# Two attention layers and a mixture of experts on one core: the later batches' preparation put into the one list of steps, loads waited for separately, maxima allowed two groups ahead

## The chip, the cores and the metric

The kernel runs on one core of a Trainium2 chip. The metric is the device time of one execution in microseconds (us). Three runs of the kernel before gave 1730.03, 1732.39 and 1735.74 us; the median is 1732.39. Smaller is better.

Engine names as in the profile: PE is TensorE (PEld its weight loads), DVE VectorE, ACT ScalarE, POOL GpSimd, SP SyncE, which here only issues DMAs (SPq is its queue).

## The reference, cut to what matters

Two blocks on x of shape (4, 1024, 128), each with a layernorm before, a layernorm after and a residual. The first is causal attention with 16 heads whose keys and values come from a latent of 32 columns; the second is causal attention with 16 heads of 8 columns and rotary angles, then a router that sends each token to 2 of 8 experts.

```
# first block, h = layernorm(x)
q = einsum('bld,dhk->blhk', h, Wq);  lat = einsum('bld,dc->blc', h, Wkv_down)
k, v = (einsum('blc,chk->blhk', lat, W) for W in (Wk_up, Wv_up))
a = softmax(where(causal, einsum('bqhd,bkhd->bhqk', q, k) / 8, -inf))
x = x + layernorm(einsum('bqhd,hdo->bqo', einsum('bhqk,bkhd->bqhd', a, v), Wout))
# second block, h = layernorm(x), h1 = layernorm(h)
q, k, v = split(h1 @ Wqkv);  q, k = rope(q), rope(k)
y = h + softmax(where(causal, q k^T / sqrt(8), -1e9)) v @ Wproj
gates = softmax(layernorm(y) @ Wgate);  top 2 of 8, capacity 1024 per expert
x = x + layernorm(y + sum_e gate_e * (gelu(in_e @ W1_e + b1_e) @ W2_e + b2_e))
```

## The kernel before, in words

Wq and Wk_up are multiplied into one matrix (absorbed_q), Wv_up and Wout into another (absorbed_o), so the first attention works on the 32 latent columns. For each batch the kernel needs, before any of its scores: the layernorm of x on DVE (xn), its transpose (xn_t, by PE, copied out of PSUM by ACT), the latent turned on its side in two parts (latent, 96 rows, high part copied by ACT and low part subtracted by DVE) and the latent in rows (latent_rows). The function latents(b, n) on PE makes these, three PSUM tiles for each batch.

Heads are handled in groups of 4. There are 32 groups: 0 to 15 are the first attention (4 batches of 4 groups, "stage 1"), 16 to 31 the second ("stage 2"). A group passes through these steps:

- "queries" (stage 1): two 128x512 products on PE into a PSUM tile, split by DVE into a high and a low part (q_high, q_low), then 12 DMAs of SP into stack, a ring of 3 slots. In stage 2 the step is "load", 15 DMAs of SP from DRAM scratch.
- "max": 24 items. PE makes scores into one of two PSUM tiles (tile_ps, L1107), DVE takes each row's maximum (L1490). After the last, "parts" and "rows" put the maxima into two rows that SP stores beside the queries (L794).
- "score": PE makes the transposed scores less the maximum in one of two banks of score_ps (three in stage 2; L1129), ACT takes the exponential (L930), POOL masks the diagonal block (L709).
- "values" and, in stage 1, "sums": PE multiplies the exponentials by the latent (L1147) and by ones (L1156).

Behind every fourth group of stage 1 comes a chain for the batch (project, two norms, h, qkv, rotate, qk), behind every fourth of stage 2 another (turn, project, norm, router). Stage 2 is followed by the experts.

A class Plan makes one list of steps when the kernel is built, and every engine goes through this list in order, taking its own part of each step; semaphores join them. So the order on PE, DVE, ACT and SP is fixed, and a step that waits holds all that stands behind it on its engine. The plan keeps times for each engine from a table of costs; choices() says which steps may come next. A max item of group g may come when g is at most one above the group whose scores are being placed, and when its load is due; score 0 of a group may come when its rows are due.

What stands outside the list in the kernel before: the preparation of all four batches. PE waits for all twelve weight DMAs (L1009, w_loaded), makes the absorbed matrices, does latents(0, 4), then queries of group 0, and then, at the step "others", latents for batches 1, 2 and 3 in a row, ahead of the queries of group 1 and all maxima. DVE does the norms of batches 0 and 1 ahead of the list and those of 2 and 3 at "others".

## Time and profile before

| | us |
|---|---|
| median of three runs | 1732.39 |
| the profiled execution | 1742.4 |
| its span | 1740.7 |
| PE busy | 1535.4 (88%) |
| DVE busy | 1168.3 (67%) |
| ACT busy | 798.4 (46%) |
| POOL busy | 356.5 (20%) |

The span is the stretch from the first to the last instruction of the profiled execution. A row of windows gives each engine's busy time in that stretch with its number of instructions, the granted TensorE clock (1.00 is full speed), the DMA engines' share and GB/s. In the trace the first maximum on DVE starts at 79.65 us, the first score at 116.49, the first values of stage 2 at 896.9, the last at 1493; the experts fill the stretch from about 1560 to 1685.

### The profile page before, as it was taken

What the parts mean: (1) busy time and instruction counts of PE and PEld (TensorE: products, weight loads), DVE (VectorE), ACT (ScalarE), POOL (GpSimd) and SP (SyncE); (2) the same over time, 40 slices, a digit from 0 to 9 for tenths busy, and PEclk for the clock granted to TensorE, in tenths of its full rate; (3) what the DMA queues carried; (4) which work ended last, traced back from release to release, by engine and by line L of the source; (5) the groups of instructions that cost most, each with busy time, mean ns of one, the idle gap of its engine ahead of it and who ended that gap; (6) DMA issues with size and microseconds to landing.
All of it is one profiled execution on the core that took longest, in us unless ns stands there. A gap on an engine that the chain in (4) does not pass through costs nothing.

```text
span 1740.7 us, 27955 instructions
## 1 busy us (share of the span) xinstructions
PE 1535.4 (88%) x9809; PEld 893.0 (51%) x9809; DVE 1168.3 (67%) x3500; ACT 798.4 (46%) x1605; POOL 356.5 (20%) x469
## 2 busy tenths in 40 slices
PE   4889999999999999999999999999999999529960
PEld 3544555555555455545555455555555555318850
DVE  3575666777667676787666888887887885324426
ACT  1115455354544545364554665556546456203322
POOL 1001111012111021013221122124113213234552
PEclk9569999999999999999998999899979989759985
DMA  3220111211211021120100106111000100023424
GB/s 85 61 49 7 43 28 38 50 38 38 86 38 34 18 86 38 37 50 21 69 25 20 32 21 266 32 27 40 20 20 29 43 4 5 10 61 81 135 73 122
DMA packets 69412, 86.24 MB, mean 50 GB/s; under 512 B 12826, under 2 KB 54953, under 8 KB 68760
## 3 DMA queue, kind: packets, MB, share of 16 engines
q1 hardware_dynamic: 65176, 79.14, 17.3%
q0 software_dynamic: 4096, 5.32, 1.0%
q8 instruction: 78, 1.28, 0.3%
q14 instruction: 62, 0.51, 0.1%
HBM read 31.76 MB, written 29.49 MB: 35 GB/s over the span
## 4 chain that ended last, share of the span: by engine, by line
PE 73%; DVE 12%; issue 6%; ACT 6%; DMA 1%; POOL 1%; SPq 1%; POOLq 0%; DVEq 0%; ACTq 0%
PE score_ps L1129 17%; PE tile_ps L1107 17%; PE value_ps L1147 16%; DVE tile_ps L1490 7%; PE score_ps L1156 7%; PE tile_ps L1318 3%; ACT probs L930 2%; PE score_ps L1308 2%; PE tile_ps L1092 2%; PE tile_ps L1184 2%; PE tile_ps L1166 1%; DVE max_of L1490 1%; PE score_ps L1203 1%; ACT hidden L995 1%; PE tile_ps L1046 1%
## 5 line engine op out<-in xcount | busy, mean ns | idle before, releaser
L1490 DVE CUSTOM_DVE_ANT_0 tile_ps<-tile_ps,late_key 128x128 f32<-128x128 f32 (+7 forms) x1024 | 758.1, 781 | 272.0 <-PE tile_ps L1107 265.2
L930 ACT ACTIVATE probs<-score_ps 128x512 f32<-128x512 f32 (+2 forms) x1280 | 644.6, 557 | 536.0 <-PE score_ps L1129 525.3
L709 POOL TENSOR_SCALAR_AFFINE_SELECT probs<-probs 128x512 f32<-128x512 f32 x256 | 162.3, 635 | 1000.2 <-ACT probs L930 999.2
L1129 PE MATMUL score_ps<-stack,latent 98*128 98x512 f32 (+2 forms) x768 | 252.5, 393 | 12.6 <-ACT probs L930 8.1
L1107 PE MATMUL tile_ps<-stack,q_all 96*128 96x512 f32 (+2 forms) x768 | 238.6, 401 | 17.2 <-DVE max_of L1490 14.4
L1107 PE MATMUL tile_ps<-latent,stack 96*128 96x512 f32 (+2 forms) x768 | 231.5, 395 | 15.2 <-DVE max_of L1490 9.3
L1129 PE MATMUL score_ps<-q_all,stack 104*128 104x512 f32 (+2 forms) x768 | 225.8, 386 | 1.5 <-DMA q_all<-max_rows 0.8
L1107 PEld LDWEIGHTS tile_ps<-stack,q_all 96*128 96x128 f32 x768 | 133.6, 204 | 131.1 <-DVE max_of L1490 87.4
L1129 PEld LDWEIGHTS score_ps<-stack,latent 98*128 98x128 f32 x768 | 130.5, 189 | 116.8 <-issue 49.2
L1107 PEld LDWEIGHTS tile_ps<-latent,stack 96*128 96x128 f32 x768 | 127.5, 199 | 115.8 <-DVE max_of L1490 85.9
L1129 PEld LDWEIGHTS score_ps<-q_all,stack 104*128 104x128 f32 x768 | 135.9, 202 | 78.6 <-ACT probs L930 55.0
L1147 PE MATMUL value_ps<-probs,latent_rows 128*32 128x512 f32 (+3 forms) x1536 | 163.7, 498 | 1.1 <-ACT attended L886 0.2
L1147 PE MATMUL value_ps<-probs,x_rows 128*9 128x512 f32 (+3 forms) x1536 | 162.5, 500 | 1.9 <-POOL probs L709 1.4
L1156 PE MATMUL score_ps<-probs,ones 128*32 128x512 f32 (+3 forms) x1536 | 158.9, 486 | 0.0
L1490 DVE DVE_READ_ACCUMULATOR2_ANT max_of<- 128x1 f32 x1024 | 145.0, 142 | 0.0
L1156 PEld LDWEIGHTS score_ps<-probs,ones 128*32 128x32 f32 x1536 | 49.3, 110 | 75.2 <-issue 69.7
L731 POOL DMA_INDIRECT token_out<-expert_out,out_at x64 | 62.3, 974 | 75.1 <-DVE expert_out L1732 57.2
L995 ACT ACTIVATE hidden<-score_ps,b 128x512 f32<-128x512 f32 x64 | 43.6, 688 | 65.8 <-PE score_ps L1308 65.7
L678 POOL DMA_INDIRECT slots_in<-attended,late x64 | 63.0, 985 | 49.4 <-issue 49.4
L713 POOL COPY wide_inv<-turn_inv 128x512 f32<-128x512 f32 x32 | 22.2, 694 | 201.5 <-DVE turn_inv L1512 201.5
L1318 PE MATMUL tile_ps<-w,hidden 128*128 128x128 f32 x512 | 59.6, 275 | 0.0
L1318 PEld LDWEIGHTS tile_ps<-w,hidden 128*128 128x128 f32 x512 | 59.0, 192 | 0.7
(176 smaller groups left out, 1211.1 us busy)
## 6 DMA issues: line engine op xcount, KB each, us to landing
stack<-q_high SPq DMA_DIRECT2D x128, 128.0 KB
stack<-q_low SPq DMA_DIRECT2D x64, 128.0 KB
q_all<-q_scratch SPq DMA_DIRECT2D x48, 128.0 KB
stack<-k_scratch SPq DMA_DIRECT2D x192, 32.0 KB
expert_in<-slots_in SPq DMA_DIRECT2D x8, 520.0 KB, 5.7
q_scratch<-products SPq DMA_DIRECT2D x8, 512.0 KB, 3.5
slots_in<-attended SPq DMA_DIRECT2D x2, 2048.0 KB, 8.7
token_out<-attended SPq DMA_DIRECT2D x2, 2048.0 KB, 18.2
```

The lines of the kernel that those rows point to most:

```text
L678: pool.indirect_dma_start(out=slots_in, out_offset=bass.IndirectOffsetOnAxis(ap=put_at[:, k, m:m + 1], axis=0), in_=rows_to[:, k, m, :], i ...
L709: pool.affine_select(out=part, in_=part, compare_op=ALU.is_ge, fill=0.0, base=0, pattern=[[0, GROUP], [1, P]], channel_multiplier=-1).then ...
L731: pool.indirect_dma_start(out=token_out, out_offset=bass.IndirectOffsetOnAxis(ap=out_at[:, e, m:m + 1], axis=0), in_=expert_out[:, e % 2, ...
L930: act.activation(out, scores, ACT.Exp, scale=KDIM ** -0.5 if s.g < FIRST2 else HD2 ** -0.5).then_inc(probs_ready, 1)
L995: act.activation(hidden[:, c, f, :], score_ps[:, unit % 2, :], ACT.Gelu, bias=b1[:, e, f:f + 1]).then_inc(hid_done, 1)
L1092: last = pe.matmul(tile[:, BANK * c:BANK * (c + 1)], absorbed_q[:, head:head + P], xn_t[:, at:at + BANK], start=True, stop=True)
L1107: last = pe.matmul(tile[:, col:col + wide], queries_of(s.g, h, STACK, slice(P * qb, P * (qb + 1))), keys_of(s.g, h, STACK, slice(k0, k0 + ...
L1129: last = pe.matmul(bank[:, at:at + BANK - start], keys_of(s.g, h + k, ROWS2, slice(P * kb, P * (kb + 1))), queries_of(s.g, h + k, ROWS2, s ...
L1147: last = pe.matmul(value_ps[LATENT * h:LATENT * h + (LATENT if s.g < FIRST2 else HD2 + 1), off:], v, probs[:, GROUP * (quad % PROBS) + h, ...
L1156: last = pe.matmul(sum_ps[LATENT * h:LATENT * (h + 1), off:], ones[:, 0:LATENT], probs[:, GROUP * ((QUADS * s.g + s.what) % PROBS) + h, off:],
L1318: last = pe.matmul(tile_ps[:, 1, BANK * c + P * m:BANK * c + P * (m + 1)], hidden[:, c, f, P * m:P * (m + 1)], w2[:, e % 2, f, :], start=f ...
L1490: ins = dve.tensor_tensor_reduce(row, row, late_key[:, SEQ - keys:], 1.0, MASKED, ALU.add, ALU.max, max_of[:, h, qb:qb + 1])
```

## The change

Four things are changed.

1. The DMAs of the weights are waited for one by one: Wq, Wk_up and Wv_up (first_w) by the first transposes, Wout (wout_in, now issued behind batch 1's x) by the absorbed_o product, the down weights (down_in) by the first latent, the other five (w_loaded, now 5 DMAs) by the steps that use them.
2. latents() is gone. The head of the kernel makes the absorbed_q product and the transpose of batch 0 alone. The rest are steps of the list: "early norm" (batches 2 and 3), "early" turn (two halves), latent and rows. The turn and rows go through the banks of score_ps, with a copy by ACT; the latent goes through a tile and both its parts are made by DVE. They are one chain that the plan places like the other chains. The queries of a batch wait for its turn, the maxima of a batch's groups for its latent.
3. A max item may be placed up to two groups above the group of the scores (AHEAD), its last item only when the rows of the group before are due.
4. The plan takes 6000 ns in place of 2500 for the time from the issue to the landing of a stage 1 load; group 1's queries are placed when group 0's load is due.

```diff
+AHEAD = 2
+def early_steps(b):
+    steps = [("early norm", what[:2]) for _, what in norm_pieces(0)] if b >= 2 else []
+    if b:
+        steps += [("early", ("turn", half)) for half in range(CHUNKS)]
+    return steps + [("early", ("latent", 0)), ("early", ("rows", 0))]
...
-            self.loaded[g] = self.sp + 2500
+            self.loaded[g] = self.sp + 6000
...
-        if g < ALL and g <= score_g + 1 and g in self.loaded:
+        known = g >= FIRST2 or ("early", g // GROUPS, ("rows", 0)) in self.passed
+        known = known and (self.item % len(self.items) < len(self.items) - 1 or g == 0 or g - 1 in self.rows_in)
+        if g < ALL and g <= score_g + AHEAD and g in self.loaded and known:
...
-        for g in range(2):
-            self.special.append((0, "queries", g, None))
-            self.do_special(-1)
-            if g == 0:
-                self.add("others", 0, None)
+        self.special.append((0, "queries", 0, None))
+        self.do_special(-1)
+        self.add("others", 0, None)
+        self.special.append((self.loaded[0], "queries", 1, None))
+        for b in range(BATCH):
+            self.follow(b, early_steps(b), self.pe)
...
             pe.wait_ge(consts, 8)
-            pe.wait_ge(w_loaded, 16 * 12)
+            pe.wait_ge(first_w, 16 * 3)
...
+            def early(s):
+                (name, half), b = s.what, s.g
+                if name == "turn":
+                    pe.wait_ge(normed, SB * (b + 1))
+                    bank = bank_at(s)
+                    for m in range(CB):
+                        last = pe.transpose(bank[:, P * m:P * (m + 1)], xn[:, SB * b + CB * half + m, :], ident[:])
+                    last.then_inc(scores_ready, 1)
+                    return
...
+            def latent_parts(s):
+                tile, at, low = tile_at(s), slice(SEQ * s.g, SEQ * (s.g + 1)), slice(LATENT, 2 * LATENT)
+                dve.tensor_copy(latent[0:STACK, at], tile[0:STACK, :]).then_inc(high_ready, 1)
+                highs += 1
+                dve.wait_ge(high_ready, highs)
+                dve.tensor_tensor(latent[low, at], tile[low, :], latent[low, at].bitcast(F32), ALU.subtract).then_inc(tile_done, 1)
```

The next two blocks show the head of PE's queue, before and after. tile_ps and score_ps are PSUM, ident with xn is the transpose of a batch, down the down weights, absorbed_q the queries' weights, L1107 (after: L1149) the scores for the maxima.

```order
L1031 MATMUL tile_ps<-attended,probs 32x128 x16
L1040 MATMUL tile_ps<-ident,xn 128x128 x8
L1046 MATMUL tile_ps<-xn_t,down 96x512 x2
L1052 MATMUL tile_ps<-down,xn_t 128x32 x8
L1092 MATMUL tile_ps<-xn_t,absorbed_q 128x512 x2
L1040 MATMUL tile_ps<-ident,xn 128x128 x8
L1046 MATMUL tile_ps<-xn_t,down 96x512 x2
L1052 MATMUL tile_ps<-down,xn_t 128x32 x8
L1040 MATMUL tile_ps<-ident,xn 128x128 x8
L1046 MATMUL tile_ps<-xn_t,down 96x512 x2
L1052 MATMUL tile_ps<-down,xn_t 128x32 x8
L1040 MATMUL tile_ps<-ident,xn 128x128 x8
```

The same place after the change:

```order
L1054 MATMUL tile_ps<-ident,xn 128x128 x8
L1132 MATMUL tile_ps<-xn_t,absorbed_q 128x512 x2
L1092 MATMUL score_ps<-attended,probs 32x128 x16
L1113 MATMUL tile_ps<-xn_t,down 96x512 x2
L1120 MATMUL score_ps<-down,xn_t 128x32 x8
L1103 MATMUL score_ps<-ident,xn 128x128 x8
L1113 MATMUL tile_ps<-xn_t,down 96x512 x2
L1120 MATMUL score_ps<-down,xn_t 128x32 x8
L1132 MATMUL tile_ps<-xn_t,absorbed_q 128x512 x2
L1149 MATMUL tile_ps<-latent,stack 128x256 x8
L1149 MATMUL tile_ps<-latent,stack 128x384 x4
```

The queries of group 0 (L1132) now stand ahead of absorbed_o and of batch 0's latent; batch 1 alone is prepared ahead of the maxima. Batch 2 comes among the maxima of group 0 (behind 17 of 24 items), batch 3 among the scores of group 0.

On DVE the norm of batch 2 begins ahead of the maxima of group 0 and goes on between them (after the change; L1531 is the maximum, stats to rstd the norm's pieces, q_high and q_low the split of group 1's queries):

```order
L1408 BN_AGGR mean_var<-stats 128x2 x8
L1412 TENSOR_SCALAR var_eps<-mean_var 128x8
L1508 CAST q_high<-tile_ps 128x1024
L1511 TENSOR_TENSOR q_low<-tile_ps,q_high 128x1024
L1531 ISA tile_ps,max_of<-tile_ps,late_key 128x128
L1531 ISA max_of 128x1
L1531 ISA tile_ps,max_of<-tile_ps,late_key 128x128
L1531 ISA max_of 128x1
L1417 TENSOR_SCALAR newton<-var_eps 128x8
L1531 ISA tile_ps,max_of<-tile_ps,late_key 128x128
```

In the kernel before the whole norms of batches 2 and 3 stand ahead of the split of group 1's queries.

The last place is on PE, later in stage 1, where the queries of group 3 (before) and group 4 (after) are followed by their neighbours. Before:

```order
L1092 MATMUL tile_ps<-xn_t,absorbed_q 128x512 x2
L1129 MATMUL score_ps<-stack,latent 128x256 x4
L1166 MATMUL tile_ps<-ident,sum_inv 128x128 x4
L1147 MATMUL value_ps<-probs,latent_rows 32x384 x4
L1156 MATMUL score_ps<-probs,ones 32x384 x4
L1129 MATMUL score_ps<-stack,latent 128x256 x4
L1107 MATMUL tile_ps<-latent,stack 128x512 x2
L1129 MATMUL score_ps<-stack,latent 128x512 x2
```

After:

```order
L1132 MATMUL tile_ps<-xn_t,absorbed_q 128x512 x2
L1171 MATMUL score_ps<-stack,latent 128x512 x2
L1208 MATMUL tile_ps<-ident,sum_inv 128x128 x4
L1189 MATMUL value_ps<-probs,latent_rows 32x256 x4
L1198 MATMUL score_ps<-probs,ones 32x256 x4
L1171 MATMUL score_ps<-stack,latent 128x512 x2
L1189 MATMUL value_ps<-probs,latent_rows 32x128 x4
L1198 MATMUL score_ps<-probs,ones 32x128 x4
```

Before, maxima of the group before the loaded one go on behind the queries (L1107); after, no maxima stand there until the new group's own, 23 rows further on.

Counted in the list: at the first score of a group the maxima stood 0.08 or 0.17 of a group beyond the needed ones in all of groups 1 to 16 before, and 0.5 to 0.83 after (0.75 at group 16). Between a group's queries or load and its first max item stood 4 to 24 other max items before (17 or more in most groups), and 0 or 6 in groups 4 to 15, 3 to 24 in groups 16 to 30 and 1 in group 31 after. In seven groups of stage 2 (17, 19, 21, 25, 26, 29 and 30) nothing but 4 to 8 max items stood between a group's rows and its first score before; after it is five groups (19, 21, 25, 28 and 29) with 3 to 10.

## Rows read from the trace of the kernel before

**Rows 1.** The profile page, busy time and share of each engine.
```profile
PE 1535.4 (88%) x9809; PEld 893.0 (51%) x9809; DVE 1168.3 (67%) x3500; ACT 798.4 (46%) x1605; POOL 356.5 (20%) x469
```
**Rows 2.** The page's chain that ended last, shares by engine.
```profile
PE 73%; DVE 12%; issue 6%; ACT 6%; DMA 1%; POOL 1%; SPq 1%; POOLq 0%; DVEq 0%; ACTq 0%
```
**Rows 3.** Windows of 40 us: busy time of each engine, clock, DMA.
```profile
80.00:120.00 40.00, 32.74 (x69) 17.11 (x70) 32.81 (x92) 1.08 (x2) 0.00 (x0) 0.54 0.19 41
...
920.00:960.00 40.00, 35.49 (x210) 22.82 (x210) 27.06 (x106) 13.83 (x28) 3.48 (x6) 0.86 0.07 22
...
1080.00:1120.00 40.00, 36.71 (x214) 21.57 (x214) 35.64 (x125) 19.81 (x40) 5.06 (x8) 0.87 0.08 23
...
1280.00:1320.00 40.00, 39.45 (x214) 23.70 (x214) 29.09 (x101) 21.87 (x45) 7.00 (x10) 0.83 0.02 4
...
1360.00:1400.00 40.00, 36.94 (x205) 21.87 (x204) 33.61 (x112) 17.65 (x36) 5.03 (x7) 0.87 0.09 24
```
**Rows 4.** Timeline, 0 to 60 us: start, us, engine, line, operation.
```profile
2.39 0.42 SPq L750 DMA_DIRECT2D attended<-in_wv  x1
...
9.74 2.14 DVE L1387 TENSOR_SCALAR xn<-x_rows,mean_var,rstd 128x128 f32<-128x128 f32 x8
...
17.67 1.94 PE L1012 MATMUL tile_ps<-ident,attended 128*128 128x128 f32 x8 [17.67 <-DMA gain<-in_ln_b]
...
25.70 1.93 PE L1031 MATMUL tile_ps<-attended,probs 64*32 64x128 f32 x32
...
37.33 3.67 PE L1092 MATMUL tile_ps<-xn_t,absorbed_q 128*128 128x512 f32 x4 [1.07 <-ACT latent_rows L886]
...
42.40 1.23 DVE L1479 TENSOR_TENSOR q_low<-tile_ps,q_high 128x1024 fp32r<-128x1024 f32 x1
...
43.71 1.25 SPq L765 DMA_DIRECT2D stack<-q_high  x2
...
52.27 1.64 DVE L1360 BATCH_NORM_STATS2 stats<-x_rows 128x6 f32<-128x128 f32 x8
...
53.00 1.95 PE L1040 MATMUL tile_ps<-ident,xn 128*128 128x128 f32 x8
...
56.06 3.73 PE L1046 MATMUL tile_ps<-xn_t,down 128*96 128x512 f32 x4 [1.11 <-ACT xn_t L886]
...
57.16 2.13 DVE L1387 TENSOR_SCALAR xn<-x_rows,mean_var,rstd 128x128 f32<-128x128 f32 x8
```
**Rows 5.** Timeline, 60 to 126 us.
```profile
69.44 3.46 PE L1052 MATMUL tile_ps<-down,xn_t 128*128 128x32 f32 x16
...
79.65 0.29 DVE L1490 CUSTOM_DVE_ANT_0 tile_ps<-tile_ps,late_key 128x128 f32<-128x128 f32 x1
...
111.88 0.29 DVE L1508 CAST max_rows<-tile_ps 128x128 fp32r<-128x128 f32 x1
...
116.49 0.63 PE L1129 MATMUL score_ps<-stack,latent 98*128 98x512 f32 x2
```
**Rows 6.** DMA issues of the page's kind: KB each, median us to landing.
```profile
attended<-in_wv SPq DMA_DIRECT2D x1, 128.0 KB, 5.2
```
**Rows 7.** A window of 1 us, columns as in rows 3.
```profile
53.00:54.00 1.00, 1.00 (x6) 1.00 (x7) 0.92 (x5) 0.38 (x1) 0.00 (x0) 0.50 0.00 0
```
**Rows 8.** Timeline, 558 to 575 us, PE.
```profile
565.54 1.07 PE L1147 MATMUL value_ps<-probs,latent_rows 128*32 128x512 f32 x8
...
567.40 0.96 PE L1107 MATMUL tile_ps<-latent,stack 96*128 96x512 f32 x4
```
**Rows 9.** L1092, all its executions: ns min/median/max.
```profile
L1092 PE MATMUL tile_ps<-xn_t,absorbed_q x64: 589/593/1220, 37.3 to 756.9; 128*128 128x512 f32 x64
```
**Rows 10.** Chain of waits, 160 to 880 us, by line.
```profile
by line: PE score_ps L1129 18.5%; PE value_ps L1147 18.4%; PE tile_ps L1107 17.3%; PE score_ps L1156 15.1%; DVE tile_ps L1490 5.4%; ACT probs L930 4.2%; issue 3.7%; PE tile_ps L1184 3.2%; PE tile_ps L1092 2.8%; PE score_ps L1203 1.9%; PE ti
```
**Rows 11.** Groups of DVE instructions, 880 to 1490 us.
```profile
L1490 DVE CUSTOM_DVE_ANT_0 tile_ps<-tile_ps,late_key 128x1024 f32<-128x1024 f32 (+3 forms) x481 | 357.7, 780 | 88.2 <-PE tile_ps L1107 84.0 <-issue 0.7 <-DVE late L1659 0.3
L1490 DVE DVE_READ_ACCUMULATOR2_ANT max_of<- 128x1 f32 x481 | 68.1, 142 | 0.0
```

168 lines of the change are left out of this document (93 added, 75 removed).

## The prediction

> **What bounds the kernel now.** I read the page's busy times first: PE is busy for 1535.4 us of 1740.7 (88%) and DVE for 1168.3 (67%) [rows 1], and PE has 73% of the chain that ended last [rows 2]. That is an average over stages, so I went through the windows of 40 us, and then through the timeline of the head. The reader is to see three stages.
>
> The head, 0 to 116 us, is not bound by any engine's whole work. PE does nothing until 17.67 us, because it waits for the last of twelve weight DMAs (it is put down to gain<-in_ln_b), although the last of its own three, Wv, was issued at 2.39 to 2.81 and such a DMA lands 5.2 us later [rows 4, 6]: at 8.0 us. Then come absorbed matrices, batch 0's latent, queries of group 0 (37.33), the preparation of batches 1 to 3 in a row (the transposes of batch 2 at 53.00, latent rows of batch 3 at 69.44), and only at 79.65 DVE's first maximum [rows 4, 5]. Group 0's load had landed by 53 us, when the DMA share is 0.00 again [rows 7]: maxima could have started more than 20 us earlier. From 80 to 120 us PE and DVE are both busy for about 32.8 of 40 us and the granted clock is 0.54, so mostly the 1.2 GHz level [rows 3]; the first score comes at 116.49 [rows 5].
>
> Stage 1 (to 896.9, 48 us for a group) is PE's. In its chain, from 160 to 880 us, L1129, L1147, L1107 and L1156 on PE make up 69% and the maxima on DVE 5.4% [rows 10]. Stage 2 (to 1493, 37 us for a group) has no sums on PE, and DVE with norms and router beside the maxima gets near. Its poorest windows, 920 to 960, 1080 to 1120, 1280 to 1320 and 1360 to 1400, have a clock of 0.83 to 0.87, and in the three of them with most idle time PE is busy for only 35.5 to 36.9 us while ACT has fallen to 14 to 20 [rows 3]: PE is held at maxima, the scores wait for them. These are places where only maxima stand between a group's rows and its first score.
>
> **The change part by part**, against the profiled execution's 1742.4 us, which is 10 us above the median; differences are carried over to the median unscaled.
>
> *Separate waits.* PE starts at 8.0 in place of 17.67 us: 9.7 us. Is something late next? The transposes, Wq x Wk and their copies take from 17.67 to 25.70, so 8.0 us [rows 4]; they end at 16.0. The norm of batch 0 is done at 9.74 + 2.14 = 11.9 [rows 4], hidden. The transpose of x (1.95) and its copy (1.1, from transposes to latent at 53.00 + 1.95 and 56.06) lead to queries of group 0 at 19.1.
>
> *absorbed_o and batch 0's latent behind the queries.* That is what brings the queries from 37.33 to 19.1 [rows 4], 18.2 us with the above. The split then ends at 19.1 + 6.3 = 25.4 (before: 37.33 to 43.63 [rows 4]); DVE's norm of batch 1 is long over. Load of group 0: 43.71 to 53 before, 9.3 us, so it lands at 34.8.
>
> *Batch 1 ahead, batches 2 and 3 moved.* Between queries 0 and queries 1 PE now has absorbed_o (1.93), latent and rows of batch 0 (3.73 + 3.46), and transposes, latent and rows of batch 1 (1.95 + 0.6 for the copy + 3.73 + 3.46) [rows 4, 5]: 18.9 us, all at the slow level. Queries 0 end at 22.8, so queries 1 run from 41.7 to 45.4 and their split ends at 47.9. The load at 34.8 is hidden by this. DVE's own work, two latents of 2.46 us (twice the 1.23 of q_low) and the first pieces of norm 2, fits beside it. DVE's first maximum comes at 47.9 in place of 79.65: 31.8 us earlier.
>
> *Group 0's maxima with batch 2 among them.* Before, from the first maximum to the maxima's rows: 111.88 - 79.65 = 32.2 us [rows 5]. Now DVE has besides: a norm takes 59.29 - 52.27 = 7.0 us [rows 4], of which 2.5 are done; 4.5 are left, with a latent (2.46) and the first pieces of norm 3 (2.3): 9.3. PE has besides 1.95 + 3.73 + 3.46 = 9.1. If these lay fully beside each other and beside idle time it would cost 4 us; one after the other 18. Both engines are busy for 82% there [rows 3], so neither is cover for long; I take 11, near the dearer engine's 9.3. Three max items fewer stand ahead of the rows (-2.6, of which 1.2 come back on PE later). The first score is at 116.49 - 31.8 + 11 - 2.6 = 93.1.
>
> *Batch 3 among scores.* PE's bound region takes its transposes, latent and rows. The slow level's 9.1 us is the upper bound; a 512-column product has a median of 593 ns against 1220 for the slowest ones of the head [rows 9], which gives 4.5. I take 4. Head in all: -23.4 + 1.2 + 4 = -18; bounds -30 and -8.
>
> *Maxima two ahead.* The lead at the start of stage 2 grows by 0.75 - 0.17 = 0.58 of a group. For stage 1 that is more PE work: L1107 has 17.3% of 720 us over 15 groups, 8.3 us each [rows 10], so +5. Stage 2 is relieved of it. If PE alone bounds it, it gives back the 5. If DVE does, an item's maxima cost (357.7 + 68.1) / 481 = 0.885 us, 32 in a group are 28.3, and 0.58 of it is 16.4 [rows 11]. Beside that, stretches of maxima alone fall from seven to five. The four windows with a clock of 0.83 to 0.87 lose (0.14 + 0.13 + 0.17 + 0.13) x 40 = 23 us of full clock, and idle PE time there is 4.5 + 3.3 + 0.6 + 3.1 = 11.5 [rows 3]; at best 34 comes back. I take 20, near DVE's 16.4, as ACT's low share in these windows says that scores wait for maxima.
>
> *The load ahead of its maxima.* With two ahead a load is used soon after it lands. It takes 2.5 + 9.3 = 11.8 us from the end of the queries. In group 4, 12 scores, 6 values and sums and some turns stand in between; one full pair is 567.40 - 565.54 = 1.86 us [rows 8], six of these widths are 4.5 full ones, 8.4, with the scores (about 3) and turns (1.6) 13: 1 us over. PE stands in order, so where DVE is behind, all of PE's queue waits. Bounds 0 and 3 us for each of 27 groups (80); I take +4 in all, since the one place worked out is covered.
>
> In the sum: -18 + 5 - 20 + 4 = -29. The profiled execution would be 1713, the median **1703 us**.
>
> A rule that speaks against the change: in windows of low PE activity the trace shows the granted clock fall (0.54 from 80 to 120, 0.83 to 0.87 in the poor windows of stage 2) [rows 3]. The Trainium skill, "TensorE: Matmul & The Clock Gate", section "HAM oscillation — how this bites in real kernels", says that a kernel which runs short bursts of products between waits for DMAs is thrown back to the half rate at each of them. By that rule every load that comes late costs a slow stretch on top of the wait; this gives the third rival below its second part. No row here shows such a wait, the trace before has none of them in stages 1 and 2.
>
> **The rivals.**
>
> *Only the head gains.* Two ahead moves maxima, stage 2 is bound by PE, and the 5 us come back and no more: -18 + 4 = -14, so 1718. For it: PE is busy for 39.45 of 40 us even in a poor window (1280). Against: ACT's idle time there.
>
> *The stalls of stage 2 go for good.* Head -18, stage 1 +5, stage 2 -34, loads 0: -47, 1685. For it: the lead is never below what is needed for long. Against: five stretches of maxima alone are left, and DVE's work is the same in sum.
>
> *Slower: loads late.* Place: PE's queue at each group's first max item, behind the queries or load. The first item waits for stack_in with everything behind it. At x us for each of 27 groups it costs 27x; with a slow stretch behind each wait, of which half is lost (some 3 us long, 1.5 lost), 27(x + 1.5). It beats the gain of 33 from x = 1.2 without and at once with slow clocks. At x = 1 with slow clocks: +67 - 33, 1766; without them 1726. For it: group 31's load has one max item and no score ahead of it, groups 6, 10 and 14 one score and the projections. Against: 13 us of cover in group 4, and that the DMA queue is idle.
>
> *It doesn't move.* Batch 2's norm, latent and rows make group 0's maxima last 18 us longer and not 11, and stage 2's gain is 0: -8 or less, about 1728.
>
> **How the numbers follow.** Forecast (1692 to 1712) 0.50; only the head 0.20; stalls gone 0.13; no move 0.07; slower 0.10. A measurement of this kernel can tell 0.3%, about 5 us, from no change. Faster: 0.50 + 0.20 + 0.13 = 0.83, with the slow end of "only the head" near the bound, less 0.01: 0.82. Same: 0.07 + 0.01 = 0.08. Slower: 0.10. The range holds the forecast, the head alone and most of "stalls gone": 1680 to 1729; it leaves the slow rival and the tail out.
>
> **What would show it.** PE's first transpose at about 8 us, queries of group 0 at 19, DVE's first maximum at 48, the rows of group 0 at 88 and the first score at 93. If the first maximum is right and the score late, the mixture of maxima and batch 2 is what I mis-sized. The first values of stage 2 would come at 896.9 - 18 + 5 + 4 = 888, the last at about 1464. In the poor windows of stage 2, clock and ACT should rise. Waits of L1149 for a DMA of stack would show the loads' rival. It would be wrong if stage 1 takes over 10 us longer than before from first score to last value, or if stage 2 keeps its 596 us.

## The result and the profile after

| | before | after |
|---|---|---|
| median | 1732.39 us (5 runs, 1729.29 to 1735.74) | 1715.49 us (5 runs, 1713.47 to 1719.44) |
| ratio after/before | | 0.9881, 95% interval 0.9856 to 0.9906 |
| profiled execution | 1742.4 | 1713.47 |
| its span | 1740.7 | 1711.7 |

The change is 17 us faster by the medians and 29 us by the two profiled executions, of which the one before was 10 us above its median and the one after 2 us below. By the ratio it is 20.6 us; the quotient of the two medians is 0.9902, at the edge of the interval. In the 54 runs of the kernel before that were timed beside the experiments its medians were 1736.9, 1735.9 and 1736.5 us, so the five here lie low and the ratio is the better measure. The stages below come from the profiled executions, so their sum is the 29; the ratios of the experiments are what decides between versions.

Three marks cut the span: the first product of the values (L1147 before, L1189 after), the first one of stage 2, and the last.

| us | before | after | difference | forecast |
|---|---|---|---|---|
| start to first values | 122.9 | 89.6 | -33.3 | -23.4 (to the first score) |
| stage 1, first values to first values of stage 2 | 774.0 | 798.6 | +24.6 | +14 |
| stage 2, first to last values | 596.4 | 577.5 | -18.9 | -20 |
| last values to end | 247.4 | 246.0 | -1.4 | 0 |

To the first score, which is what the -23.4 was for, the profile has 82.79 - 116.49 = -33.7. The first values of stage 2 come at 888.2 (888 was forecast) and the last at 1465.7 (1464).

The timeline of the head after, in the places of [rows 4] and [rows 5] (start, us, engine, line, operation):

```profile
7.97 1.94 PE L1037 MATMUL tile_ps<-ident,attended 128*128 128x128 f32 x8 [7.97 <-DMA attended<-in_wv]
...
19.09 3.61 PE L1132 MATMUL tile_ps<-xn_t,absorbed_q 128*128 128x512 f32 x4 [1.11 <-ACT xn_t L904]
...
22.62 1.08 PE L1092 MATMUL score_ps<-attended,probs 64*32 64x128 f32 x32
...
23.63 1.96 PE L1113 MATMUL tile_ps<-xn_t,down 128*96 128x512 f32 x4
...
36.88 3.23 PE L1132 MATMUL tile_ps<-xn_t,absorbed_q 128*128 128x512 f32 x4
...
42.56 0.29 DVE L1531 CUSTOM_DVE_ANT_0 tile_ps<-tile_ps,late_key 128x128 f32<-128x128 f32 x1
...
78.59 0.29 DVE L1549 CAST max_rows<-tile_ps 128x128 fp32r<-128x128 f32 x1
...
82.79 1.05 PE L1171 MATMUL score_ps<-stack,latent 98*128 98x512 f32 x2
```

PE starts when Wv has landed, at 7.97 where 8.0 was forecast, and runs the queries of group 0 at 19.09 (19.1). From there it is faster than forecast: absorbed_o takes 1.08 us, batch 0's latent 1.96 and its rows 1.97, which were priced at 1.93, 3.73 and 3.46. The first maximum is at 42.56 (47.9), the rows at 78.59 (88), the first score at 82.79 (93).

Windows of 40 us after (columns as in [rows 3]):

```profile
40.00:80.00 40.00, 30.43 (x84) 16.84 (x83) 35.75 (x120) 1.58 (x3) 0.00 (x0) 0.62 0.18 40
...
280.00:320.00 40.00, 36.32 (x263) 22.86 (x253) 24.50 (x75) 13.75 (x27) 3.16 (x5) 0.96 0.19 41
...
480.00:520.00 40.00, 36.33 (x257) 23.59 (x261) 23.84 (x68) 13.84 (x27) 3.16 (x5) 0.96 0.19 41
...
680.00:720.00 40.00, 36.34 (x265) 23.12 (x263) 24.68 (x69) 14.46 (x28) 3.16 (x5) 0.96 0.19 41
...
1360.00:1400.00 40.00, 32.34 (x196) 19.04 (x195) 30.90 (x108) 17.87 (x37) 4.41 (x7) 0.83 0.08 22
```

In the maxima of group 0 (40 to 80) DVE is busy for 35.75 of 40 us, up from 32.81 in [rows 3]: with batch 2's work among them this stretch is DVE's. Stage 1 has three new poor windows, one for each projection inside it, with PE at 36.3 and ACT at 13.8 to 14.5. Each of the three has a little of the half clock level (0.96; 0.73 from 300 to 305 us). Of the four poor windows of stage 2 in [rows 3], the places 920, 1080 and 1280 now have a clock of 1.00, and ACT is busy for 24 to 28 us there. A poor stretch is left from 1320 to 1400, with clocks of 0.87 and 0.83 and PE at only 32.34 in its second half.

One of the three, on PE and then on SP:

```profile
293.92 0.95 PE L1171 MATMUL score_ps<-stack,latent 98*128 98x512 f32 x2
294.70 1.88 PE L1132 MATMUL tile_ps<-xn_t,absorbed_q 128*128 128x512 f32 x4
296.42 0.60 PE L1208 MATMUL tile_ps<-ident,sum_inv 128*128 128x128 f32 x4
299.25 0.30 PE L1156 MATMUL tile_ps<-ident,max_parts 128*128 128x128 f32 x1 [2.23 <-DVE q_low L1511]
300.00 0.65 PE L1216 MATMUL tile_ps<-ident,wide_inv 128*128 128x128 f32 x4 [0.45 <-POOL wide_inv L730]
301.44 4.80 PE L1226 MATMUL tile_ps<-absorbed_o,attended 128*128 128x128 f32 x26 [0.78 <-DVE attended L1558]
```

```profile
299.13 1.16 SPq L783 DMA_DIRECT2D stack<-q_high  x2
```

The values of group 4 may not go on before the projection, so the scores have run into the three slots of probs; the maxima of group 5 are all done, and those of group 6, which the limit of two groups would allow, wait for a load whose first DMA is issued at 299.13 (the ring has three slots, so it can't come before group 3 is through). So the rows step, which waits 2.23 us for DVE's split of the queries, stands at the head of PE's queue with nothing beside it. Before, maxima lay in this place.

PE's longest waits between the first scores and the end of stage 2, whose windows run from 130 to 870 us and from 880 to 1475 us:

```profile
PE tile_ps L1156 <- DVE q_low L1511: 6.7, 3, 2.2
PE tile_ps L1149 <- DVE max_of L1531: 5.8, 21, 0.5
```

```profile
PE tile_ps L1149 <- DVE max_of L1531: 11.4, 17, 1.8
PE tile_ps L1149 <- DMA stack<-k_scratch: 3.5, 1, 3.5
```

No wait for a load shows in stage 1, and one of 3.5 us in stage 2 (group 31, the one that has a single max item ahead of it).

The time from the first values of a group to those of the next, in us, read from the traces (g4 is group 4):

| | g0 | g1 | g2 | g3 | g4 | g5 | g6 | g7 | g12 | g13 | g14 | g15 | g16 |
|---|---|---|---|---|---|---|---|---|---|---|---|---|---|
| before | 41.8 | 47.7 | 41.6 | 47.7 | 51.4 | 52.3 | 48.0 | 47.8 | 51.4 | 52.4 | 45.3 | 46.4 | 47.7 |
| after | 59.4 | 48.8 | 41.8 | 42.1 | 60.2 | 52.3 | 46.8 | 42.1 | 60.2 | 49.9 | 46.9 | 46.5 | 33.6 |

Group 0 alone takes 17.6 us more. Groups 4, 8 and 12 take 8.8 more, and groups 3, 7 and 11 5.6 to 5.7 less.

### The profile page after: what moved, and what is told of

Read it like the earlier page. It is cut to its first block, busy times and chain, and to the rows that moved or that the text cites. A ratio compares the mean times of both kernels' runs of the same rounds, so it can differ in the third digit from the quotient of the medians.

```text
span 1711.7 us, 27976 instructions
## 1 busy us (share of the span) xinstructions
PE 1513.2 (88%) x9809; PEld 877.2 (51%) x9809; DVE 1174.2 (69%) x3504; ACT 792.3 (46%) x1604; POOL 358.9 (21%) x469
## 4 chain that ended last, share of the span: by engine, by line
PE 75%; DVE 11%; issue 7%; ACT 4%; DMA 1%; POOL 1%; SPq 0%; POOLq 0%; DVEq 0%; ACTq 0%
PE tile_ps L1149 18%; PE score_ps L1171 17%; PE value_ps L1189 17%; PE score_ps L1198 7%; DVE tile_ps L1531 6%; PE tile_ps L1359 3%; PE score_ps L1349 2%; PE tile_ps L1226 2%; PE tile_ps L1132 2%; ACT probs L952 1%; PE tile_ps L1208 1%; PE score_ps L1246 1%; DVE max_of L1531 1%; ACT hidden L1020 1%; PE tile_ps L1216 1%
## 5 line engine op out<-in xcount | busy, mean ns | idle before, releaser
L1531 DVE CUSTOM_DVE_ANT_0 tile_ps<-tile_ps,late_key 128x128 f32<-128x128 f32 (+7 forms) x1024 | 757.6, 780 | 213.3 <-PE tile_ps L1149 206.2
L726 POOL TENSOR_SCALAR_AFFINE_SELECT probs<-probs 128x512 f32<-128x512 f32 x256 | 166.1, 651 | 949.1 <-ACT probs L952 948.8
L1149 PE MATMUL tile_ps<-stack,q_all 96*128 96x512 f32 (+2 forms) x768 | 233.4, 393 | 19.4 <-DVE max_of L1531 12.7
L1149 PE MATMUL tile_ps<-latent,stack 96*128 96x512 f32 (+2 forms) x768 | 233.7, 395 | 16.2 <-DVE max_of L1531 10.8
L1171 PE MATMUL score_ps<-q_all,stack 104*128 104x512 f32 (+2 forms) x768 | 219.2, 376 | 1.4 <-ACT probs L952 1.1
L1149 PEld LDWEIGHTS tile_ps<-stack,q_all 96*128 96x128 f32 x768 | 129.9, 198 | 137.7 <-DVE max_of L1531 89.3
L1149 PEld LDWEIGHTS tile_ps<-latent,stack 96*128 96x128 f32 x768 | 125.9, 196 | 135.0 <-DVE max_of L1531 86.2
L1171 PEld LDWEIGHTS score_ps<-q_all,stack 104*128 104x128 f32 x768 | 131.8, 195 | 67.8 <-ACT probs L952 45.9
L1189 PE MATMUL value_ps<-probs,latent_rows 128*32 128x512 f32 (+3 forms) x1536 | 164.5, 500 | 1.2 <-POOL probs L726 0.6
L1189 PE MATMUL value_ps<-probs,x_rows 128*9 128x512 f32 (+3 forms) x1536 | 161.8, 494 | 1.5 <-ACT sum_inv L904 0.8
L1531 DVE DVE_READ_ACCUMULATOR2_ANT max_of<- 128x1 f32 x1024 | 144.1, 141 | 0.0
L1349 PE MATMUL score_ps<-expert_in_t,w_parts 128*128 128x512 f32 x192 | 54.1, 418 | 5.9 <-DVE expert_in_t L1784 2.7
```

The lines of the kernel that those rows point to most:

```text
L726: pool.affine_select(out=part, in_=part, compare_op=ALU.is_ge, fill=0.0, base=0, pattern=[[0, GROUP], [1, P]], channel_multiplier=-1).then ...
L1149: last = pe.matmul(tile[:, col:col + wide], queries_of(s.g, h, STACK, slice(P * qb, P * (qb + 1))), keys_of(s.g, h, STACK, slice(k0, k0 + ...
L1171: last = pe.matmul(bank[:, at:at + BANK - start], keys_of(s.g, h + k, ROWS2, slice(P * kb, P * (kb + 1))), queries_of(s.g, h + k, ROWS2, s ...
L1189: last = pe.matmul(value_ps[LATENT * h:LATENT * h + (LATENT if s.g < FIRST2 else HD2 + 1), off:], v, probs[:, GROUP * (quad % PROBS) + h, ...
L1349: mm = pe.matmul(score_ps[:, unit % 2, :], w1_parts[:, e % 2, low_w, P * f:P * (f + 1)], expert_in_t[:, e % 2, low_x, BANK * c:BANK * (c + ...
L1531: ins = dve.tensor_tensor_reduce(row, row, late_key[:, SEQ - keys:], 1.0, MASKED, ALU.add, ALU.max, max_of[:, h, qb:qb + 1])
```

## The experiments

All ratios are to the kernel before, timed beside them: e1 to e4 together, then e5 to e8, then e9 to e12. Stage times are of the one profiled execution of each. Where two kernels have the same list in a stretch, the traces show how far such a time moves by itself. The lists of before, e1 and e2 are the same from group 16 on, with 596.4, 591.1 and 591.7 us in stage 2; those of the change, e3, e5 and e8 are too, with 577.5 to 581.5. So 4 to 5 us in stage 2 can't be read as a difference between two kernels. By the traces' records of the granted clock, stage 2 of before has 81.9 us at the half level (1.2 GHz), that of e1 and of e2 64.9.

| kernel | ratio (95%) | first values | stage 1 | stage 2 |
|---|---|---|---|---|
| the change | 0.9881 (0.9856 to 0.9906) | 89.6 | 798.6 | 577.5 |
| e1 separate waits only | 0.9944 (0.9921 to 0.9968) | 110.1 | 775.0 | 591.1 |
| e2 change, one ahead | 0.9838 (0.9807 to 0.9868) | 91.2 | 781.2 | 591.7 |
| e3 before, two ahead | 1.0048 (1.0027 to 1.0070) | 123.4 | 794.2 | 580.4 |
| e4 two ahead from group 14 | 0.9760 (0.9728 to 0.9791) | 90.2 | 801.4 | 558.4 |
| e5 one ahead in 3, 7, 11 | 0.9923 (0.9897 to 0.9949) | 92.2 | 806.1 | 581.5 |
| e6 rows first | 0.9752 (0.9721 to 0.9783) | 87.2 | 788.5 | 570.4 |
| e7 from 14, rows first | 0.9733 (0.9702 to 0.9764) | 90.0 | 781.8 | 565.4 |
| e8 landing 2500 | 0.9958 (0.9930 to 0.9985) | 85.4 | 820.7 | 578.1 |
| e9 from 15, rows first | 0.9801 (0.9774 to 0.9828) | 87.0 | 780.2 | 583.6 |
| e10 two ahead to group 14 | 0.9912 (0.9886 to 0.9938) | 90.2 | 793.5 | 592.6 |
| e11 from 14, rows ranked first | 0.9726 (0.9697 to 0.9756) | 87.2 | 795.3 | 556.5 |
| e12 from 12, rows first | 0.9766 (0.9737 to 0.9794) | 89.0 | 786.7 | 569.9 |

**e1, the separate waits alone in the kernel before.**

```diff
-            pe.wait_ge(w_loaded, 16 * 12)
+            pe.wait_ge(first_w, 16 * 3)
...
+            pe.wait_ge(wout_in, 16)
...
+                pe.wait_ge(down_in, 16 * 3)
```

> The kernel before with the weights waited for one by one (Wout's DMA behind batch 1's x) and nothing else changed. Theory (the head is a serial chain from PE's first transpose, so its start is worth what it is early): PE starts at 8.0 in place of 17.7 us and the whole program is 9.7 us earlier, 1723 us, ratio 0.9945; first maximum on DVE at 70 us. Rival (the start is hidden by DVE's norms or by batch 1's x): under 3 us, ratio over 0.998.

The ratio, 0.9944, is 9.7 us (the interval 5.6 to 13.7): the theory's number. PE's first transpose came at 8.14 us, 9.5 earlier, and the first maximum at 67.2, 12.4 earlier. So by the ratio the start of PE passes to the end nearly whole, and nearly half of the change's 1.2% could be had with this alone.

**e2, the change with one ahead.**

```diff
-AHEAD = 2
+AHEAD = 1
```

> The changed kernel with AHEAD = 1, the rest as changed. Theory A (two ahead costs in stage 1 and gives back more in stage 2, a small gain in sum): stage 1, from the first values to the first values of stage 2, falls from 798.6 to about 780 us, stage 2 grows from 577 to about 595 us; the time is 1712 to 1722, so near the changed kernel's 1715. Rival B (two ahead is what gains): 1735 us or more. Rival C (two ahead only harms): 1700 us or less, with stage 2 at 580 or under.

Stage 1 fell by 17.4 us and stage 2 grew by 14.2, both as theory A had them; but the ratio, 0.9838, is below its range of 0.988 to 0.994, and above rival C's 0.981: two ahead, as the change has it, is no gain. All six runs of e2 (1706.2 to 1713.2 us) are below all five of the change (1713.5 to 1719.4). Against before, groups 0 to 15 take 47.1, 47.8, 41.5, 47.8, 51.4 and so on: group 0 is 5.3 us longer and group 12 1.9, all others within 0.4. The list is another one than before in group 0 alone, where batch 3's preparation stands, so the 5.3 are what that costs among the scores. Group 12's 1.9 are not of the list: its order is that of before, and the trace has a dip of the clock there (0.66 in the window from 690 to 695 us); e7, with the same order and no dip, takes 51.5 (51.4 before).

**e3, the kernel before with two ahead.**

```diff
-        if g < ALL and g <= score_g + 1 and g in self.loaded:
+        if g < ALL and g <= score_g + 2 and g in self.loaded and (self.item % len(self.items) < len(self.items) - 1 or g == 0 or g - 1 in self.rows_in):
...
-            self.loaded[g] = self.sp + 2500
+            self.loaded[g] = self.sp + 6000
```

> The kernel before (old head, all weights waited for together) with maxima up to two groups ahead, the last item held until the rows of the group before are due, and the 6000 ns of landing time. Theory A: stage 1 longer by about 15 us, stage 2 shorter by about 19, in sum within 0.5% of the kernel before (ratio 0.993 to 1.003), and the three stretches around the projections, with PE held and ACT idle, appear here as well. Rival B: ratio under 0.990. Rival C: ratio over 1.005.

Between theory A's 1.003 and rival C's 1.005, and nearer to C: 1.0048, 8 us slower, with stage 1 up by 20.2 and stage 2 down by 16.0. Group 0 takes 52.7 (41.8), groups 4, 8 and 12 take 61.1, 60.1 and 60.1. The same pattern in a kernel without the new head: the two parts of the change add up, -0.0162 (e2) and +0.0048 give 0.9886 (the 6000 ns are in both).

**e4, two ahead from group 14 on.**

```diff
-        if g < ALL and g <= score_g + AHEAD and g in self.loaded and known:
+        if g < ALL and g <= score_g + (AHEAD if score_g >= 14 else 1) and g in self.loaded and known:
```

> The changed kernel, but two ahead only from the scores of group 14 on; one ahead until then. Theory A (in stage 1 the maxima done early are missing as filler where the projection chain holds the values, and in stage 2 the lead relieves DVE): stage 1 like the one-ahead kernel's plus the shifted maxima, about 785 us, stage 2 at 577 or below; 1700 us, ratio 0.981 to the kernel before. Rival (stage 1 is longer because batch 3's preparation and the later loads lie in it, whatever the lead): no change against the changed kernel, 1715 us.

Better than theory A's 0.981, and its stages aren't right: stage 1 is 801.4 for about 785, and stage 2 558.4. Groups 0 to 13 are those of one ahead, then group 14 takes 51.2 and group 15 61.0 (45.3 and 46.4 in e2). The trace of PE at the end of group 15, and SP's DMAs of the maxima's rows:

```profile
871.07 0.30 PE L1156 MATMUL tile_ps<-ident,max_parts 128*128 128x128 f32 x1 [0.31 <-DVE max_of L1531]
...
874.24 1.97 PE L1149 MATMUL tile_ps<-stack,q_all 96*128 96x512 f32 x4 [0.96 <-DVE max_of L1531]
876.76 2.40 PE L1149 MATMUL tile_ps<-stack,q_all 96*128 96x512 f32 x4 [0.55 <-DVE max_of L1531]
879.51 1.22 PE L1149 MATMUL tile_ps<-stack,q_all 96*128 96x512 f32 x2 [0.35 <-DVE max_of L1531]
882.71 0.48 PE L1156 MATMUL tile_ps<-ident,max_parts 128*128 128x128 f32 x1 [1.98 <-DVE max_parts L1542]
884.52 0.80 PE L1149 MATMUL tile_ps<-stack,q_all 96*128 96x256 f32 x2 [1.34 <-DMA stack<-k_scratch]
885.89 0.79 PE L1149 MATMUL tile_ps<-stack,q_all 96*128 96x256 f32 x2 [0.57 <-DVE max_rows L1549]
886.48 0.63 PE L1171 MATMUL score_ps<-q_all,stack 104*128 104x512 f32 x1
```

```profile
882.41 4.75 SPq L812 DMA_DIRECT2D q_all<-max_rows  x4
```

There are no scores and no values between 870.2 and 886.5 us; the clock of that stretch is 0.62. PE makes maxima of group 17 at DVE's pace while the scores of group 16 wait, because the rows step of group 16 (L1156 at 871.07) was placed late: maxima are ranked ahead of it. It also came behind the load of group 18 in the list, and SP issues in order, so the rows, which DVE had copied by 872.24, left only at 882.41, behind that load's DMAs. That gave the new theory: what costs is not the lead, but that maxima two groups above stand in the list ahead of the rows (and with them of the scores) of the next group.

**e5, maxima left over for the projection.**

```diff
-        if g < ALL and g <= score_g + AHEAD and g in self.loaded and known:
+        if g < ALL and g <= score_g + (1 if score_g % GROUPS == GROUPS - 1 and score_g < FIRST2 - 1 else AHEAD) and g in self.loaded and known:
```

> The changed kernel, but the lead is held at one while the scores of groups 3, 7 and 11 are placed, so that maxima are left for the stretch of the projection (and three waits in the widen and flip steps that order needs). Theory A (two ahead has used up the maxima that filled PE while the projection chain holds the values): the time from the first values of group 4 to those of group 5, 60.2 us in the changed kernel and 51.4 with one ahead, falls to 54 or less, the same in groups 8 and 12, and groups 3, 7 and 11 rise by less than that; in sum 5 to 12 us faster than the changed kernel's 0.988, ratio about 0.983. Rival (these groups are long because of their load that is waited for, or their maxima have only been moved): the pairs 3+4, 7+8, 11+12 keep their sum of 102 us, ratio 0.988.

Theory A falls in this form: 0.9923, no faster than the change. Groups 4, 8 and 12 take 62.9, 62.9 and 64.5. The pairs 3+4, 7+8 and 11+12 take 102.8, 107.9 and 109.4 (102.3 each in the change), so the rival's unchanged sum holds for the first alone. The maxima did fill the projection, but group 5's were then done so late that its scores waited for them (windows of 5 us):

```profile
335.00:340.00 5.00, 4.64 (x56) 2.32 (x56) 5.00 (x12) 1.57 (x4) 0.77 (x2) 1.00 0.00 0
340.00:345.00 5.00, 2.73 (x8) 1.06 (x6) 4.95 (x13) 0.50 (x2) 0.00 (x0) 1.00 0.39 111
```

PE is at 2.73 of 5, ACT at 0.50 and DVE full. With the filler the stretch moved from the projection to the next group's first score.

**e6, rows first.** The added condition asks that the rows of the group between be due before a max item two above is placed. e5 to e8, e11 and e12 have besides three added waits that other orders need: POOL's widen waits for the spread before it, DVE's flip and its first turn for the widen before. No cost of them shows: e7, which has them, has the list of e2 in groups 0 to 13, and its groups 0 to 11 take what e2's do within 0.2 us.

```diff
-        if g < ALL and g <= score_g + AHEAD and g in self.loaded and known:
+        if g < ALL and g <= score_g + AHEAD and g in self.loaded and known and (g <= score_g + 1 or g - 1 in self.rows_in):
```

> The changed kernel, with a max item two groups above the scores placed only when the rows of the group between are due (and the same three waits). Theory A (the long first group and part of the stretches before a first score in stage 2 come from maxima of two groups above that stand ahead of work that the next scores need): group 0, 59.4 us between first values, falls to 52 or less, and stage 2 keeps its 577 us or falls; ratio 0.980. Rival B (the lead costs DVE's price wherever it is built up, 0.9 us for each item): what group 0 saves returns in groups 1 to 4; ratio 0.988.

0.9752, better than the theory's 0.980, and clearly better than the change. Group 0 takes 49.7 us as expected. In the changed kernel group 0 ended in the same way as e4's group 15 (upper block: the change; lower: e6, whose same stretch has scores in it):

```profile
135.00:140.00 5.00, 4.09 (x42) 2.13 (x41) 4.00 (x9) 1.08 (x2) 0.00 (x0) 1.00 0.00 0
140.00:145.00 5.00, 3.42 (x10) 1.66 (x10) 3.71 (x7) 0.98 (x2) 0.00 (x0) 1.00 0.03 7
```

```profile
135.00:140.00 5.00, 5.00 (x45) 2.72 (x44) 3.31 (x9) 2.92 (x7) 0.63 (x1) 1.00 0.01 3
140.00:145.00 5.00, 4.95 (x34) 2.95 (x33) 4.00 (x9) 2.40 (x6) 1.27 (x2) 1.00 0.00 0
```

The rival has a share: groups 0 to 3 take 189.1 in sum, 192.1 in the change and 184.2 with one ahead, so much of what group 0 saves comes back there. Groups 8 to 11 take 190.2 against 199.8 with one ahead, groups 4 to 7 210.7 against 199.8. The change and e6 reach stage 2 with the same lead, 0.75 of a group; stage 2 takes 577.5 and 570.4.

**e7, rows first from group 14 on.** Both edits, of e4 and e6, together.

> The kernel of the run before with two ahead only from the scores of group 14 on (ratio 0.976), with the rule that rows of the group between must be due, and the three waits. Its trace showed group 15 at 61.0 us against 46.4, with the rows of group 16 late and a load waited for behind it. Theory A: group 15 falls below 52 us, stage 2 rises by at most 12 (the lead is 0.54 of a group in place of 1.08); ratio 0.968 to 0.974. Rival B (the lead's DVE price is 0.9 us an item and stage 2's gain is 1.5): with half the lead the gain is half, ratio 0.979.

Theory A: 0.9733, stage 1 781.8, the same as with one ahead (781.2), stage 2 565.4. Groups 14 and 15 take 47.4 and 46.9. A lead of 0.54 of a group at stage 2 cost stage 1 nothing to speak of and went with 26 us less in stage 2 than one ahead.

**e8, the plan's landing time back at 2500 ns.**

```diff
-            self.loaded[g] = self.sp + 6000
+            self.loaded[g] = self.sp + 2500
```

> The changed kernel with 2500 in place of 6000 ns for the landing of a stage 1 load in the plan (and the three waits). Theory (a load takes 9.3 us from first issue to landing, the plan with 2500 takes 7.7): PE waits at a group's first max item for the DMA of stack, about 1.5 us or less in 13 groups, but maxima start earlier; within 0.5% of the changed kernel, 0.983 to 0.993. Rival (waits for loads are dear since everything stands behind them): slower than the changed kernel by over 1%, waits for the DMA of stack of over 20 us in sum.

Outside the theory's range: 0.9958, 0.8% slower than the change, so the rival's direction at somewhat less than its size (over 1%, over 20 us of waits). PE's waits in this kernel, and its windows behind the longest wait, which ends at 614.44:

```profile
PE tile_ps L1152 <- DVE max_of L1534: 24.0, 55, 1.7
PE tile_ps L1152 <- DMA stack<-q_low: 14.3, 9, 3.4
```

```profile
610.00:615.00 5.00, 1.63 (x8) 0.85 (x5) 0.00 (x0) 0.55 (x2) 1.49 (x3) 0.89 0.51 110
615.00:620.00 5.00, 4.96 (x29) 2.96 (x27) 2.23 (x15) 0.77 (x2) 0.00 (x0) 0.50 0.00 0
```

Nine waits for a load in stage 1, 14.3 us, which the change does not have, and stage 1 longer by 22.1. Behind the two longest (3.4 and 2.7 us, the latter until 459.76) the clock fell, to 0.50 and to 0.66; stage 1 has 43.8 us at the half level in all, the change's 14.7. So waits for loads are dear, as the slow rival of the prediction had it, its second part included, and the 6000 is what keeps the change from them. The edit alters the whole order of stage 1 too, so the 22.1 are not of the waits alone.

**e9, two ahead with rows first in stage 2 alone.** As e7, from group 15 on.

> The changed kernel with two ahead, rows first, from the scores of group 15 on, so that at the first score of stage 2 the lead is 0.21 of a group, near the 0.17 of one ahead, and no maxima are moved into stage 1. Theory (the order in stage 2 is what gains, since scores are no longer held by maxima that could stand elsewhere): stage 1 781 us, stage 2 at most 575 us (591.7 with one ahead); ratio 0.972 to 0.978. Rival (the maxima moved into stage 1 relieve DVE in stage 2, and that is the gain): stage 2 585 us or more, ratio 0.981 or more.

0.9801 and 583.6 lie between the two, nearer to the rival's 0.981 and 585. With no maxima moved (stage 1 780.2) order alone gives 8 us in stage 2, as it did at the lead of 0.75 (e6 against the change, 7). e7, with 0.54 - 0.21 = 0.33 of a group moved, takes 18 less. By [rows 11] a third of a group relieves DVE of 0.33 x 28.3 = 9.3 us only. The other half goes with the clock, as an estimate: e9 has 61.4 us at the half level in stage 2 and e7 34.1, and the 17 us by which before and e1 differ there went with 5.3.

**e10, two ahead in stage 1 alone.**

```diff
-        if g < ALL and g <= score_g + AHEAD and g in self.loaded and known:
+        if g < ALL and g <= score_g + (AHEAD if score_g < FIRST2 - 1 else 1) and g in self.loaded and known:
```

> The changed kernel with two ahead in stage 1 and one ahead from group 15 on; the lead is 0.83 at group 15 and 0.08 at group 16. Theory (being two ahead without rows first costs stage 1 by itself, through scores that wait for rows and the projection's stretch without maxima): groups 0 to 3 take 192 us as in the changed kernel (184 with one ahead), groups 4 to 7 201; stage 1 is 785 to 792, since the lead is given back in group 15; stage 2 592 as with one ahead; ratio 0.988 to 0.994. Rival (only the moved maxima cost): stage 1 781, ratio 0.984.

The theory: 0.9912, groups 0 to 3 194.0, groups 4 to 7 201.4, stage 2 592.6. Stage 1, at 793.5, is a little over its range. With the lead given back (group 15: 39.6, in the change 46.5), 12.3 us over one ahead remain. That is the price of the order. It is paid for the most part at the start: groups 0 to 3 take 9.8 us more than e2's, groups 4 to 7 and 8 to 11 1.6 each, groups 12 to 15, with the lead given back, 0.7 less. The difference to the change's stage 1, 798.6 - 793.5 = 5.1 us, is the price of the moved maxima, and is uncertain by some 2 us: up to group 14 the two lists are the same, and yet group 0 took 61.3 here and 59.4 in the change; group 15 alone has 6.9.

**e11, rows ranked first.** e4 with the rows step ahead of all others in the plan, and no limit on maxima.

```diff
-            found.append((max(ready, tile), 1.5, "special", k))
+            found.append((max(ready, tile), -1 if kind == "rows" else 1.5, "special", k))
```

> The two-ahead-from-group-14 kernel (0.976) with no limit on maxima but the rows of a group ranked ahead of every other step, and the three waits. Theory (what holds the scores is the late rows step, not the maxima themselves): as the rows-first kernel, ratio 0.971 to 0.976, group 15 under 52 us. Rival (the maxima of two groups above themselves take the place of work that scores need): as without it, group 15 at 58 us or more, 0.976 to 0.980.

0.9726, the theory, and the fastest kernel of all by the number (its interval overlaps those of e7, e6 and e4). Group 15 takes 51.5, where e4's, with rows late, takes 61.0. Stage 1 is long, 795.3, since the rank changes its order too (group 10 takes 54.9 against 48.3), and stage 2 is the shortest, 556.5.

**e12, rows first from group 12 on.**

> Two ahead from the scores of group 12 on, with rows first and the three waits. A candidate for the fastest: against the kernel from group 14 on (0.9733) the lead at stage 2 grows from 0.54 to 0.79 of a group. By the price so far (stage 1 little, if rows come first) stage 1 is 781 to 788 and stage 2 560 to 567: 1686 us, ratio 0.971 to 0.975. Rival (the lead at the projection of group 12 costs what the changed kernel's does): stage 1 790 or more, ratio 0.977.

Neither: 0.9766 is between, next to the rival's 0.977. Stage 1 stayed below 788, but stage 2 took 569.9, 4.5 us more than e7's with a larger lead (0.79). A larger lead brought no gain. That it harms in stage 2 is not shown: 4.5 us are within what one list moves by itself, and e12 has 58.0 us at the half level there against e7's 34.1.

The windows of stage 2 from 880 to 1440 us, before, the change, e2 (one ahead) and e11, one block for each kernel:

```profile
880.00:1440.00 560.00, 535.10 (x3231) 313.00 (x3224) 450.00 (x1449) 308.81 (x639) 118.29 (x164) 0.93 0.14 45
```

```profile
880.00:1440.00 560.00, 529.82 (x3303) 306.54 (x3302) 454.68 (x1450) 319.75 (x663) 122.54 (x168) 0.95 0.14 45
```

```profile
880.00:1440.00 560.00, 532.46 (x3238) 310.58 (x3237) 453.65 (x1455) 311.53 (x646) 115.92 (x160) 0.94 0.14 43
```

```profile
880.00:1440.00 560.00, 539.03 (x3422) 305.74 (x3420) 449.17 (x1450) 334.49 (x696) 128.42 (x176) 0.98 0.14 45
```

DVE is busy for 80 to 81% in all four. What differs is ACT, which does 639, 663, 646 and 696 instructions in the same 560 us, and the clock (0.93, 0.95, 0.94, 0.98): e11 gets further. That it does so because scores are there to be done is how I read it; the clock rises with it, and no run separates the two.

## Why the prediction was right, and where not

The part other than two ahead was forecast at -18 and measured at -28 (e2); two ahead with its loads was forecast at +5 - 20 + 4 = -11 and measured at +7 to +8 (e2 against the change by ratio, and e3). So the direction of the whole is right and that of the second part is wrong. The parts of the sum:

*Separate waits, 9.7 us.* Right in place (7.97 us) and in worth (e1).

*Queries of group 0 at 19.1.* Right (19.09).

*First maximum at 47.9.* It came at 42.56. The 18.9 us of PE work between queries 0 and 1 were priced wholly at the slow level's durations and took 36.88 - 22.70 = 14.2: absorbed_o, latent 0 and rows 0 ran in about half the time. Mis-sized by 5 us. "All at the slow level" was not so in the trace before either. Batch 0's own latent and rows were quicker there than the 3.73 and 3.46 of later batches that I took:

```profile
31.18 3.38 PE L1046 MATMUL tile_ps<-xn_t,down 128*96 128x512 f32 x4 [1.65 <-ACT xn_t L886]
...
34.39 1.87 PE L1052 MATMUL tile_ps<-down,xn_t 128*128 128x32 f32 x16
```

*Group 0's maxima with batch 2, +11.* From first maximum to rows it is 36.0 us against 32.2 of [rows 5]. Adding back the three max items that no longer stand there (2.6), the mixture cost 6.4 and not 11. It is less than DVE's own 9.3 of added work. That the idle time of [rows 3] would be no cover was the mistake: DVE rose to 35.75 busy of 40.

*Batch 3, +4 and +1.2.* e2's group 0 is 5.3 us longer than before's: right.

*Moved maxima, +5 in stage 1.* The size is right (5.1, change against e10). *But the step failed by what it left out:* "Two ahead moves maxima" was taken as the whole effect on stage 1, and the order costs another 12.3 (e10 against e2). Max items two above stand ahead of the rows and scores that come next; that costs at the end of group 0 and is most of it (e10; e6 takes 9.7 us out of group 0). At the projection none is left (the wait of 2.23 us, three times), which with the shorter group ahead of it comes to 1.6 us a batch. The sign of the second was in the order rows ahead of the prediction: no maxima for 23 rows behind the queries of group 4. I read them for the load, which was on time, and not for PE.

*Stage 2, -20.* Measured -18.9 in all, of which two ahead gives 14.2 (e2 against the change). The other 4.7 are no effect of the change: e1, whose stage 2 is that of before, has them too (591.1 against 596.4). Against e1 and e2, the four kernels with the change's list in stage 2 are 10 to 14 us faster there. So the 20 was too much by 6 to 10 us, and the near hit of the profile is luck. The reason was half right: I priced relief of DVE's 16.4, and e6 and e9 show 7 to 8 us from the order alone, at the same lead.

*Loads, +4.* 0 in stage 1 and 3.5 in stage 2. The slow rival did not come, by the 6000: with 2500 there are nine waits more (e8).

So the two misses of the head, 10 us to the good, and the order's 12.3 to the bad, nearly cancelled: the profiled sum is -29.0 where -29 was forecast, and the first values of stage 2 came at 888.2 where 888 was. That is luck, not a right sum. Between the medians it is -17; the 12 us between them are the 10 by which the profiled execution of before lies above its median and the 2 by which that of after lies below. About half of the 10 stands in stage 2 (before against e1). By the medians the forecast was 12 us too large, by the ratio 8. The median, 1715, is within the range, but outside the 1692 to 1712 that the forecast's 0.50 stood for.

*The signs named.* The prediction was to be wrong if stage 1 took over 10 us longer from the first score on. It took 25 longer (805.4 us from first score to the first values of stage 2, 780.4 before), so by its own sign it failed there. The sign did not fit its own sum, which had +14 in that place. The other sign, a stage 2 that keeps its 596 us, did not come. Of the four poor windows of stage 2, clock and ACT rose in three and not in the fourth.

*The rivals.* "Only the head gains" has the median's size (1718), and for the reason in part: two ahead brings no net gain (e2: 0.9838, change: 0.9881). But the rest of the change gains 28 and not 18, and it is not that stage 2 gives back what stage 1 spends; it gives back more in one order (e7: 26 us for 1) and less in another (the change: 14 for 17). The best of the runs, e11 and e7, are 2.7% faster than before, more than twice the change's gain.

What stays open: why a lead of 0.79 (e12) gives nothing over 0.54 (e7) in stage 2, and what of the clock's rise in e7 and e11 is cause. e6, e7, e9, e11 and e12 each alter order and lead in many places at once, so that it is the late rows step alone that costs is shown for the end of group 15 (e4 against e11), and argued for the rest. The stretch at the projection was not removed in any run, so its price, which groups 4 to 7 put at 1.6 us for each batch (201.4 against 199.8), was not tested by itself.

## What to carry to other kernels

When work is moved ahead of its time, ask first what it stands in front of in a queue that runs in order: two ahead from group 14 on made stage 1 20 us longer or under 1, by whether the small step that releases the next scores came before it (e4 and e7; the lead shrank from 1.08 to 0.54 with it), and two ahead throughout 17 or 7 (the change and e6). Here the wait of the serial head's first instruction was worth 9.7 us for 9.5 (e1), and that is the cheapest edit of the change. A plan's time for a load should be too long rather than too short: everything stands behind the wait, and with two ahead a number raised from 2500 to 6000 ns was worth 0.8%. And a stage time from one profile of each kernel moved by 5 us with no change to the list: look for a kernel with the same list before a difference of that size is given a reason.
